# A mixture-of-experts block on one core: expert weights queued in another order, and batch 0's gates through a small table of their own

## The chip, the cores and the metric

The kernel runs on one core of a Trainium2 chip. The metric is the device time of one execution in microseconds. One core has TensorE (PE in the profile, its weight loads PEld), VectorE (DVE), ScalarE (ACT), GpSimd (POOL) and SyncE (SP), which issues transfers and computes nothing.

## The reference

Four batches of 512 tokens with 256 features. Six rows per batch (sa, ca, ga, sb, cb, gb) come from a small matmul on `silu(c)`. A state mixer stands where attention would, then a mixture of eight experts, of which each token uses two:

```python
h = layernorm(x) * (1 + ca) + sa
x = x + ga * (tanh(h @ B.T) @ C.T + D * h)
h = layernorm(x) * (1 + cb) + sb                  # called h2 in the kernel
logits = h @ gate_w.T                             # 8 experts
mult, sel = route(logits)                         # two experts, each with a gate
act = silu(h @ w1[e].T) * (h @ w3[e].T)           # 512 wide
out = x + gb * sum over the 2 chosen e of mult_e * (act @ w2[e].T)
```

## The kernel before

**First part.** Batch by batch (b = 0 to 3) DVE takes the statistics of x (`statistics`, `normalize`), PE transposes and multiplies, ACT scales (`modulate`, `state`), and DVE adds the result to x (`residual`) and takes the second statistics. POOL computes the reciprocal roots (`power1`, `power2`), and multiplies and shifts the second normalized rows in two instructions per batch, `scale_h2(b)` (L435) and `shift_h2(b)` (L441), with rows of `mod_all`. `mod_all` holds sb, 1 + cb and gb of all batches in every partition: SP writes 12 KB of `mod_row` to DRAM (L376) and reads them back into all 128 partitions (L378). ACT writes `xhat2` (`normalize2`) and PE takes the logits from it. The engines run their own programs in the written order and meet at semaphores.

**Routing.** DVE picks the two best experts of every token (`choose`, `distances`, then `combine_weights` for the gates). Tokens are gathered by expert into tiles of 128, called slots. The first eight slots (units 0 to 7, one expert each) hold tokens of batch 0 alone, so that they can start before the other batches are routed; units 8 to 15 hold three tiles each of all batches; four extra tiles take what is left. For the first slots, DVE makes one-hot rows of the slot numbers, multiplied by the token's number (`first_slots`, L1094), PE multiplies them with `pick` (`first_table`, L756), and DVE reads the rows to fetch and the rows to add to from the result (`first_rows`, L1101 to L1105, one semaphore at the end).

**Gather.** `h2_dram` has a row of 520 numbers per token: h2, gb and the eight combine weights. SP stores h2 (`store_h2`) and gb (L384); POOL stores the weights of batch 0 (L478), waits for h2 of batch 0, all gb rows and these weights, and gathers 128 rows per slot with an indirect transfer (`fetch`, L450). `gate_y` (L1198) on DVE multiplies the expert's output with the gate column and the gb columns of the gathered rows; POOL adds the product to the output in DRAM (`add_back`, L462), each one after the one before has landed. The gathered rows lie in a ring of nine buffers over `wmod` and `mod_all`.

**Order of SP's queue.** After the inputs come the mod rows, expert 0, x1 of batch 0 (the residual, stored to the output), gb, expert 1, h2 and x1 of the next batches, experts 2 and 3, and so on. SP works through it in order, and a wait holds up all behind it. An expert is two transfers, 1.5 MB in all.

**Units.** PE transposes a unit's rows, ACT copies them (`copy_rowsT`), PE multiplies with w1 and w3 (`up`, L840), ACT takes the silu, DVE the product (`act_step`, L1191), PE multiplies with w2 (`down`, L852). PE's program has `transpose_rows` of unit 0 behind `logits(2)`. DVE waits for `h2_scaled` of all four batches ahead of unit 1's part, since `y_gated` uses the memory of `xhat2`; the count of slots of the other batches (`extra_counts`, eight small instructions from L1118) stands between unit 0's `gate_y` and unit 1's `act_step`.

Of the kernel before, what the change touches and what calls it, by code (L numbers as in the profile page):

```python
# [5 lines left out]
P = 128  # L6
# [67 lines left out]
def build(nc, x_in, bT_in, c_in, dT_in, gw_in, w_in, cond_in, wmod_in, const_in, out):  # L74
    ctx = ExitStack()
    with ctx:
# [3 lines left out]
        def sem(name):  # L80
            return ctx.enter_context(nc.semaphore(name))

        h2_dram = nc.dram_tensor("h2_gb_comb_rows", (TOKENS, HROW), F32, kind="Internal").ap()
        mod_dram = nc.dram_tensor("mod_rows", (BATCH, 3 * D), F32, kind="Internal").ap()
# [52 lines left out]
        below = sb("below", TOPK * R)  # L137
        scale = sb("scale", TOPK * R)
        keep = sb("keep", TOPK * R)
        expo = sb("expo", TOPK * R)  # L140
# [10 lines left out]
        first_hot = sb("first_slot_times_token", NB * P, F16)  # L151
# [38 lines left out]
        assert ROWS_LOW * HROW <= 2 * KD * MROW and (RING - ROWS_LOW) * HROW <= BATCH * MROW  # L190
        rows = [wmod[:, n * HROW:(n + 1) * HROW] for n in range(ROWS_LOW)] + \
            [mod_all[:, n * HROW:(n + 1) * HROW] for n in range(RING - ROWS_LOW)]
# [27 lines left out]
        first_tab_ps = bank[1][:, 0:E]  # L220
        rank_ps = bank[7][:, 0:TE + E]
# [57 lines left out]
        h2_stored = [sem(f"h2_rows_stored{b}") for b in range(BATCH)]  # L279
        gb_stored = sem("gb_rows_stored")  # L280
        x1_stored = sem("x1_stored_to_output")
        comb_stored = [sem(f"combine_weights_stored{b}") for b in range(BATCH)]
# [8 lines left out]
        first_from_ready = sem("first_rows_to_fetch_ready")  # L291
        rank_ready = sem("ranks_psum_ready")
# [4 lines left out]
        from_ready = sem("rows_to_fetch_ready")  # L297
        table_ready = sem("extra_tile_tables_ready")
# [37 lines left out]
        def _(sp):  # L336
# [11 lines left out]
            def store_x1(b):  # L348
                sp.wait_ge(x1_ready, 2 * b + 2)
                sp.dma_start(x_rows(out, b, 1), tiles(x, b, 1)).then_inc(x1_stored, 16)  # L350

            def store_h2(b):
                sp.wait_ge(h2_ready, b + 1)
                sp.dma_start(h2_dram[b * SEQ:(b + 1) * SEQ, 0:D].rearrange("(j p) d -> p j d", p=P),
                             tiles(h2, b % 2, 1)).then_inc(h2_stored[b], 16)

            def store_combine(b):
# [17 lines left out]
            sp.wait_ge(modrow_done, 1)  # L375
            sp.dma_start(mod_dram, mod_row[0:BATCH, MROW:2 * MROW]).then_inc(mod_stored, 16)  # L376
            sp.wait_ge(mod_stored, 16)
            sp.dma_start(mod_all[:, :], mod_dram.rearrange("(a b) c -> a (b c)", a=1).to_broadcast((P, BATCH * MROW)))\  # L378
                .then_inc(mod_spread, 16)
            load_expert(0)  # L380
            store_x1(0)
            sp.wait_ge(mod_spread, 16)
            for b in range(BATCH):
                sp.dma_start(h2_dram[b * SEQ:(b + 1) * SEQ, D:2 * D].rearrange("(j p) d -> p j d", p=P),  # L384
                             mod_all[:, b * MROW + 2 * D:(b + 1) * MROW].unsqueeze(1).to_broadcast((P, PB, D)))\
                    .then_inc(gb_stored, 16)
            load_expert(1)
            store_h2(0)
            store_x1(1)
            load_expert(2)  # L390
            load_expert(3)
            store_x1(2)
            store_h2(1)
            load_expert(4)
            store_x1(3)
            load_expert(5)
            store_combine(1)
            store_h2(2)
            load_expert(6)
            store_combine(2)  # L400
            load_expert(7)
# [4 lines left out]
        def _(pool):  # L406
# [23 lines left out]
            def scale_h2(b):  # L430

                pool.wait_ge(xhat2_ready, PB * (b + 1))
                if b >= 2:
                    pool.wait_ge(h2_stored[b - 2], 16)
# [8 lines left out]
            def fetch(s):  # L443
# [5 lines left out]
                source = h2_dram[0:SEQ, :] if s < E else h2_dram  # L449
# [45 lines left out]
            for s in range(4, E):  # L495
                fetch(s)
# [876 lines left out]
```

## Time and profile before

| | |
|---|---|
| time, median of 3 executions | 293.25 us (291.6 to 294.9) |
| profiled execution, its own time | 291.23 us |
| its span in the trace | 289.4 us |
| PE busy | 258.9 us |
| mean granted clock of PE over the span | 0.948 |

Times in the rows below are microseconds from the start of the span. A timeline row has start, busy time, engine, line, operation, what is written and read, the number of instructions, and in brackets the idle time before it and what ended it. "SPq" is SP's queue: its busy time is that of issuing the transfer, not of the transfer.

### The profile page before, as it was taken

To read this page: it belongs to the slowest core of one execution; us is meant where nothing else is said; L and a number is where in the kernel's file an instruction comes from. 1 tells how busy PE (TensorE), PEld (TensorE's weight loads), DVE (VectorE), ACT (ScalarE), POOL (GpSimd) and SP (SyncE) were. 2 spreads that over 40 slices of the span, in tenths; PEclk is the share of its full clock that TensorE was granted. 3 is DMA by queue.
4 is the path that set the end of the run, shared out by engine and by line. 5 is a ranking of instruction groups with operands and counts; after the bars stand their busy time and mean duration, and the time that the engine had idled before them with its cause. 6 is when DMAs were issued, how large, how long until landed. Compare 5 with 4: busy or idle time off the path is not lost.

```text
span 289.4 us, 3628 instructions
## 1 busy us (share of the span) xinstructions
PE 258.9 (89%) x1298; PEld 191.8 (66%) x1298; DVE 116.1 (40%) x393; ACT 69.8 (24%) x133; POOL 122.3 (42%) x100
## 2 busy tenths in 40 slices
PE   8998899449999995999999999999999999989820
PEld 2476688448999994866767585767667585746510
DVE  2699689667859833122222221222222122211200
ACT  2344655244331110121211212021211201022300
POOL 1113954598404237250726446280826047512240
PEclk9999999558999999799999999999999999999985
DMA  6907999999972216432443516062433116421130
GB/s 235 345 5 266 354 375 400 402 408 395 345 208 23 37 18 136 124 60 69 53 114 36 129 18 127 22 99 66 58 109 36 19 20 139 72 28 18 18 40 5
DMA packets 21741, 39.30 MB, mean 136 GB/s; under 512 B 3780, under 2 KB 16980, under 8 KB 20568
## 3 DMA queue, kind: packets, MB, share of 16 engines
q0 software_dynamic: 8096, 14.32, 25.4%
q1 hardware_dynamic: 13624, 24.71, 24.0%
q8 instruction: 12, 0.20, 0.3%
q14 instruction: 9, 0.07, 0.1%
HBM read 27.94 MB, written 11.09 MB: 135 GB/s over the span
## 4 chain that ended last, share of the span: by engine, by line
PE 57%; POOL 2%; issue 1%; DMA 1%; DVE 1%; POOLq 0%; ACT 0%; DVEq 0%
PE bank L840 31%; PE bank L852 16%; PE bank L923 5%; PE bank L937 2%; PE bank L827 2%; DMA wmod<-h_gb_comb_rows,row_from 1%; POOL out L462 1%; PE bank L930 1%; POOL mod_all L450 0%; DVE xhat_odd L1198 0%; POOL wmod L450 0%; DVE xhat_odd L1191 0%; ACT work L652 0%; DVE x L1191 0%; POOLq L320 0%
## 5 line engine op out<-in xcount | busy, mean ns | idle before, releaser
L840 PE MATMUL bank<-work,experts 128*128 128x128 f32 (+1 forms) x512 | 117.5, 390 | 0.7 <-ACT work L617 0.7
L840 PEld LDWEIGHTS bank<-work,experts 128*128 128x128 f32 x512 | 80.9, 201 | 32.5 <-ACT work L617 1.0
L462 POOL DMA_INDIRECT out<-work,row_to x24 | 37.9, 1580 | 72.7 <-DVE work L1198 58.8
L852 PE MATMUL bank<-experts,x 128*128 128x256 f32 x192 | 42.9, 380 | 0.5 <-DVE x L1191 0.5
L852 PEld LDWEIGHTS bank<-experts,x 128*128 128x128 f32 x192 | 36.4, 190 | 7.1 <-DVE x L1191 0.7
L462 POOL DMA_INDIRECT out<-xhat_odd,row_to x12 | 18.9, 1578 | 40.9 <-DVE xhat_odd L1198 33.6
L1191 DVE TENSOR_TENSOR x<-first_slot_times_token,bank 128x384 f32<-128x384 f32 x16 | 8.9, 554 | 37.7 <-PE bank L840 37.7
L628 ACT ACTIVATE stateT<-bank 128x384 f32<-128x384 f32 (+1 forms) x22 | 11.4, 519 | 50.6 <-PE bank L840 41.8
L450 POOL DMA_INDIRECT wmod<-h_gb_comb_rows,row_from x20 | 19.6, 978 | 8.6 <-issue 5.2
L1191 DVE TENSOR_TENSOR x<-stateT,bank 128x384 f32<-128x384 f32 x16 | 8.9, 554 | 32.7 <-PE bank L840 32.7
L628 ACT ACTIVATE first_slot_times_token<-bank 128x384 f32<-128x384 f32 (+1 forms) x22 | 11.4, 519 | 41.7 <-PE bank L840 38.6
L450 POOL DMA_INDIRECT mod_all<-h_gb_comb_rows,row_from x16 | 15.7, 979 | 4.9 <-issue 4.9
L620 ACT ACTIVATE work<-bank 128x384 f32<-128x384 f32 x8 | 3.9, 490 | 48.6 <-PE bank L827 48.6
L852 PE MATMUL bank<-experts,work 128*128 128x256 f32 x64 | 15.1, 379 | 0.0
L923 PE MATMUL bank<-experts,work 128*128 x32 | 14.7, 602 | 0.5 <-issue 0.2
L414 POOL TENSOR_TENSOR rstd<-var_eps,minus_half 128x4 f32<-128x4 f32 x4 | 4.1, 1017 | 20.8 <-DVE var_eps L988 20.8
L827 PE MATMUL bank<-const,wmod 128*128 128x128 f32 x40 | 6.9, 288 | 6.6 <-DMA wmod<-h_gb_comb_rows,row_from 6.6
L852 PEld LDWEIGHTS bank<-experts,work 128*128 128x128 f32 x64 | 11.6, 191 | 1.5
L1198 DVE SCALAR_TENSOR_TENSOR work<-bank,wmod 128x256 f32<-128x256 f32 x14 | 6.8, 482 | 14.0 <-PE bank L852 14.0
L712 PE MATMUL bank<-attn_w,stateT 128*128 128x256 f32 x32 | 9.8, 390 | 2.5 <-ACT stateT L550 2.5
L734 PE MATMUL bank<-gw,work 128*128 128x8 f32 x64 | 9.2, 280 | 3.1 <-DVE best L1045 3.1
L734 PEld LDWEIGHTS bank<-gw,work 128*128 128x128 f32 x64 | 9.1, 227 | 3.3 <-issue 3.3
(165 smaller groups left out, 287.7 us busy)
## 6 DMA issues: line engine op xcount, KB each, us to landing
experts<-w_in SPq DMA_DIRECT2D x8, 1024.0 KB, 10.2
experts<-w_in SPq DMA_DIRECT2D x8, 512.0 KB, 10.7
out<-x SPq DMA_DIRECT2D x4, 512.0 KB, 11.5
h_gb_comb_rows<-mod_all SPq DMA_DIRECT2D x4, 512.0 KB, 9.2
h_gb_comb_rows<-h SPq DMA_DIRECT2D x4, 512.0 KB, 8.6
wmod<-wmod_in SPq DMA_DIRECT2D x2, 768.0 KB, 5.3
mod_all<-mod_rows SPq DMA_DIRECT2D x1, 1536.0 KB, 6.5
x<-x_in SPq DMA_DIRECT2D x2, 512.0 KB, 5.1
```

The costliest lines, as they stand in the source:

```text
L450: pool.indirect_dma_start(rows[h], None, source, bass.IndirectOffsetOnAxis(ap=row_from[:, c:c + 1], axis=0))\
L462: pool.indirect_dma_start(out, bass.IndirectOffsetOnAxis(ap=row_to[:, c:c + 1], axis=0), y_gated[s % YRING], None, compute_op=ALU.add)\
L628: act.activation(silu[st % 2][:, 0:width], up1_ps[st % 2][:, 0:width], ACT.Silu).then_inc(silu_ready, 1)
L712: pe.matmul(o[:, c0:c0 + D], stateT[:, q * P:(q + 1) * P], c_ga[:, b * D:(b + 1) * D], start=True, stop=False)
L734: last = pe.matmul(logit_ps[:, q * E:(q + 1) * E], h2T[:, k * SEQ + q * P:k * SEQ + (q + 1) * P], gw[:, k * E:(k + 1) * E], start=(k == 0) ...
L827: last = pe.transpose(to, rows[s % RING][:, k * P:(k + 1) * P], ident)
L840: last = pe.matmul(ps[st % 2][:, n * u.width:(n + 1) * u.width], w[:, c0:c0 + P], rowsT[u.number % 2][:, k * u.width:(k + 1) * u.width], s ...
L852: last = pe.matmul(y_ps[s % 2][:, 0:D], actT(u)[:, k * u.width + t * P:k * u.width + (t + 1) * P], w[:, c0:c0 + D], start=(k == 0), stop=( ...
L923: last = pe.matmul(ps[st % 2][:, :], rowsT[s % 2][:, k * P:(k + 1) * P], w[:, bass.ds(off + m + k * I, I)], start=(k == 0), stop=(k == KD ...
L937: last = pe.matmul(y_ps[s % 2][:, 0:D], actT_first[0][:, k * P:(k + 1) * P], w[:, bass.ds(off + W2 + k * D, D)], start=(k == 0), stop=(k = ...
L1191: dve.tensor_tensor(to, silu[st % 2][:, 0:width], up3_ps[st % 2][:, 0:width], ALU.mult).then_inc(act_ready, 1)
L1198: dve.scalar_tensor_tensor(y_gated[s % YRING], y_ps[s % 2][:, 0:D], gate_col, r[:, D:2 * D], ALU.mult, ALU.mult).then_inc(y_gated_ready, 1)
```

## The change

- **SP's order.** Experts 0, 1 and 2 follow the inputs at once. Then x1 of batch 0, experts 3 and 4, h2 of batch 0, expert 5 and x1 of batch 1. Then SP waits until ACT has copied unit 0's transposed rows (`rowsT_ready`), and only then come x1 of batches 2 and 3, the gb rows, h2 of batch 1, expert 6, weights, expert 7 and the rest.
- **mod rows.** POOL issues the two transfers of the mod rows, and waits for the first between `power1(1)` and `power1(2)`. The gb rows go from DRAM to DRAM.
- **Batch 0's rows.** h2 of batch 0 is stored twice, once into a compact `first_dram` of 256 numbers a row. The first eight slots are gathered from there, without gb and gates.
- **Batch 0's gates.** `first_gate_values` splits the gates into two f16 parts, PE multiplies them with the one-hot rows (`first_gate_table`, ahead of `logits(2)`), and DVE sums the two parts (`first_gate_rows`). gb of batch 0 is read from `mod_all`. The one-hots no longer hold the token number; `first_tokens` multiplies it into `pick`.
- **Earlier table.** `first_table` stands between the halves of `attn(3)`. `rows_of` is cut into `rows_from` and `rows_to` with a semaphore each. `combine_weights` is cut into `gates` and the rest, with two sets of buffers.
- **POOL's order.** Behind `power2(2)` come the wait for the rows to fetch and for `first_dram`, `fetch(0)` to `fetch(3)`, `power2(3)`, `fetch(4)`, and only then `shift_h2(1)` and `scale_h2`, `shift_h2` of batches 2 and 3. The waits for the gb rows, the weights and all x1 move to units 6 and 8.

```diff
@@ SP @@
-            sp.wait_ge(modrow_done, 1)
-            sp.dma_start(mod_dram, mod_row[0:BATCH, MROW:2 * MROW]).then_inc(mod_stored, 16)
-            sp.wait_ge(mod_stored, 16)
-            sp.dma_start(mod_all[:, :], mod_dram.rearrange("(a b) c -> a (b c)", a=1).to_broadcast((P, BATCH * MROW)))\
-                .then_inc(mod_spread, 16)
             load_expert(0)
+            load_expert(1)
+            load_expert(2)
             store_x1(0)
-            sp.wait_ge(mod_spread, 16)
+            load_expert(3)
+            load_expert(4)
+            store_h2(0)
+            load_expert(5)
+            store_x1(1)
+            sp.wait_ge(rowsT_ready, 1)
+            store_x1(2)
+            store_x1(3)
             for b in range(BATCH):
...
+                sp.dma_start(h2_dram[b * SEQ:(b + 1) * SEQ, D:2 * D],
+                             mod_dram[b:b + 1, 2 * D:MROW].to_broadcast((SEQ, D))).then_inc(gb_stored, 16)
             store_h2(1)
+            load_expert(6)
+            store_combine(0)
             store_combine(1)
+            load_expert(7)
             store_h2(2)
...
@@ POOL @@
             power1(1)
+            pool.wait_ge(modrow_done, 1)
+            pool.dma_start(mod_dram, mod_row[0:BATCH, MROW:2 * MROW]).then_inc(mod_stored, 16)
+            pool.wait_ge(mod_stored, 16)
+            pool.dma_start(mod_all[:, :], mod_dram.rearrange("(a b) c -> a (b c)", a=1).to_broadcast((P, BATCH * MROW)))\
+                .then_inc(mod_spread, 16)
             power1(2)
...
             power2(2)
-            pool.wait_ge(combine_ready, 1)
-            pool.dma_start(h2_dram[0:SEQ, 2 * D:HROW].rearrange("(j p) e -> p j e", p=P),
-                           combine[:, 0:R].rearrange("p (j e) -> p j e", e=E)).then_inc(comb_stored[0], 16)
-            shift_h2(1)
             pool.wait_ge(first_from_ready, 1)
-            pool.wait_ge(h2_stored[0], 16)
-            pool.wait_ge(gb_stored, 16 * BATCH)
-            pool.wait_ge(comb_stored[0], 16)
+            pool.wait_ge(first_h2_stored, 16)
             fetch(0)
             fetch(1)
+            fetch(2)
+            fetch(3)
             power2(3)
+            fetch(4)
+            shift_h2(1)
             scale_h2(2)
...
@@ PE @@
-            attn(3)
-            first_table()
+            attn(3, first_table)
             logits(1)
             transpose_xhat2(2)
+            first_gate_table()
             logits(2)
@@ DVE @@
+            def first_gate_values():
+                values = first_gates[:, :].rearrange("p (n v) -> p n v", v=2 * E)
+                link(dve.tensor_copy(first_high[:, :], gate[:, :]))
+                link(dve.tensor_tensor(first_rest[:, :], gate[:, :], first_high[:, :], ALU.subtract))
+                link(dve.tensor_scalar(first_low[:, :], first_rest[:, :], 2048.0, None, ALU.mult))
+                dve.tensor_tensor(values[:, :, 0:E], by_expert(pick[:, 0:TOPK * R]),
+                                  first_high[:, :].unsqueeze(2).to_broadcast((P, NB, E)), ALU.mult)
...
             choose(0)
+            first_tokens()
             distances(0)
             first_slots()
+            dve.wait_ge(first_tab_ready, 1)
+            rows_from(0, E, first_tab_ps, first_from_ready)
+            rows_to(0, E, first_tab_ps, first_to_ready)
+            residual(3, (0,))
+            gates(0)
+            first_gate_values()
+            residual(3, (1,))
             combine_weights(0)
-            residual(3, (0,))
-            first_rows()
-            residual(3, (1,))
+            first_gate_rows()
             choose(1)
```

## Rows read from the trace of the kernel before

**Rows 1.** Page: span, TensorE's busy time, granted clock in 40 slices of 7.2 us.

```profile
span 289.4 us, 3628 instructions
...
PE 258.9 (89%) x1298; PEld 191.8 (66%) x1298; DVE 116.1 (40%) x393; ACT 69.8 (24%) x133; POOL 122.3 (42%) x100
...
PEclk9999999558999999799999999999999999999985
```

**Rows 2.** Busy time by 2 us windows: PE, PEld, DVE, ACT, POOL, clock, DMA share, GB/s.

```profile
14.00:16.00 2.00, 2.00 (x11) 1.05 (x9) 2.00 (x9) 0.98 (x3) 0.00 (x0) 1.00 0.03 9
...
34.00:36.00 2.00, 1.75 (x12) 1.67 (x13) 0.10 (x1) 2.00 (x5) 1.92 (x3) 1.00 1.09 375
...
60.00:62.00 2.00, 0.08 (x1) 0.08 (x2) 1.90 (x4) 0.00 (x0) 1.87 (x2) 0.50 0.99 385
...
68.00:70.00 2.00, 2.00 (x20) 2.00 (x20) 1.94 (x4) 0.09 (x1) 1.73 (x2) 1.00 1.08 351
```

**Rows 3.** Chain of work that ended last, around unit 8 (start, length, what).

```profile
107.38 1.54 POOL out L462
...
115.58 0.53 PE bank L827 x2
```

**Rows 4.** Timeline, 48 to 63 us: the first gather and its waits.

```profile
48.42 2.37 POOL L441 TENSOR_TENSOR h<-h,mod_all 128x1024 f32<-128x1024 f32 x1
...
48.76 2.06 DVE L1103 TENSOR_SCALAR empty<-token,const 128x8 f32<-128x8 f32 x1
...
53.74 3.55 PE L734 MATMUL bank<-gw,work 128*128 128x8 f32 x16 [3.11 <-DVE best L1045]
...
53.96 1.07 POOL L450 DMA_INDIRECT wmod<-h_gb_comb_rows,row_from  x1 [3.17 <-DMA h_gb_comb_rows<-combine]
...
61.92 0.69 PE L827 MATMUL bank<-const,wmod 128*128 128x128 f32 x2 [4.62 <-DMA wmod<-h_gb_comb_rows,row_from]
...
62.64 0.38 ACT L617 ACTIVATE work<-bank 128x256 f32<-128x256 f32 x1 [2.75 <-PE bank L827]
```

**Rows 5.** Timeline, 20 to 46 us: mod rows, POOL's multiplications, first slots.

```profile
20.64 0.34 SPq L376 DMA_DIRECT2D mod_rows<-mod_row  x1
...
22.27 0.36 SPq L378 DMA_DIRECT2D mod_all<-mod_rows  x1
...
30.34 2.37 POOL L435 TENSOR_TENSOR h<-work,mod_all 128x1024 f32<-128x1024 f32 x1
...
34.22 0.20 POOL L422 TENSOR_TENSOR shift<-minus_mean,rstd 128x4 f32<-128x4 f32 x1
...
40.28 1.45 ACT L544 ACTIVATE work<-bank,mod_col 128x512 f32<-128x512 f32 x2 [2.88 <-PE bank L669]
...
41.42 0.19 DVE L1053 CAST chosen<-best_at 128x8 f32<-128x8 uint32 x1
...
43.50 0.17 DVE L1089 TENSOR_SCALAR first_count<-bank 128x8 f32<-128x8 f32 x1 [0.58 <-PE bank L749]
...
44.09 1.87 DVE L1094 TENSOR_SCALAR first_slot_times_token<-iota_h,first_slot,const 128x128 f16<-128x128 f16 x8
```

**Rows 6.** Timeline, 64 to 82 us: last multiplication on POOL, unit 1.

```profile
64.67 2.38 POOL L435 TENSOR_TENSOR h<-xhat_odd,mod_all 128x1024 f32<-128x1024 f32 x1
...
79.32 0.69 DVE L1191 TENSOR_TENSOR work<-first_slot_times_token,bank 128x512 f32<-128x512 f32 x1 [0.46 <-PE bank L840]
...
80.81 1.89 PE L852 MATMUL bank<-experts,work 128*128 128x256 f32 x8
```

**Rows 7.** DMA issues of the first 90 us: median us from issue to landing.

```profile
mod_all<-mod_rows SPq DMA_DIRECT2D x1, 1536.0 KB, 6.5
...
wmod<-h_gb_comb_rows,row_from POOLq DMA_INDIRECT x5, 7.3
...
h_gb_comb_rows<-combine POOLq DMA_DIRECT2D x1, 16.0 KB, 5.7
```

**Rows 8.** The same view of the whole span.

```profile
wmod<-h_gb_comb_rows,row_from POOLq DMA_INDIRECT x20, 3.6
```

More of the change, by code:

```diff
@@ L136, in build @@
         pick = sb("pick", BATCH * TOPK * R, F16)
-        below = sb("below", TOPK * R)
+        below = [sb(f"below{n}", TOPK * R) for n in range(2)]
         scale = sb("scale", TOPK * R)
-        keep = sb("keep", TOPK * R)
-        expo = sb("expo", TOPK * R)
+        keep = [sb(f"keep{n}", TOPK * R) for n in range(2)]
+        expo = [sb(f"expo{n}", TOPK * R) for n in range(2)]
         expo_sum = sb("expo_sum", NB)
@@ L189, in build @@
         ROWS_LOW = 5
-        assert ROWS_LOW * HROW <= 2 * KD * MROW and (RING - ROWS_LOW) * HROW <= BATCH * MROW
+        assert ROWS_LOW * HROW <= 2 * KD * MROW and MROW + (RING - ROWS_LOW) * HROW <= BATCH * MROW
         rows = [wmod[:, n * HROW:(n + 1) * HROW] for n in range(ROWS_LOW)] + \
-            [mod_all[:, n * HROW:(n + 1) * HROW] for n in range(RING - ROWS_LOW)]
+            [mod_all[:, MROW + n * HROW:MROW + (n + 1) * HROW] for n in range(RING - ROWS_LOW)]
+        first_gb = mod_all[:, 2 * D:MROW]
         WIDE = LATER_TILES * P
@@ L494, in _ @@
             pool.wait_ge(h2_ready, BATCH)
-            for s in range(4, E):
+            for s in range(5, E):
                 fetch(s)
-            pool.wait_ge(x1_stored, 16 * BATCH)
+            pool.wait_ge(first_x1_stored, 16)
+            pool.wait_ge(first_to_ready, 1)
             for u in plan:
@@ L502, in _ @@
                     pool.wait_ge(from_ready, 1)
-                    for b in range(1, BATCH):
+                    pool.wait_ge(gb_stored, 16 * BATCH)
+                    for b in range(BATCH):
                         pool.wait_ge(h2_stored[b], 16)
@@ L572, in exponentials @@
                 act.wait_ge(below_ready, b + 1)
-                act.activation(expo[:, :], below[:, :], ACT.Exp, scale=-1.0).then_inc(expo_ready, 1)
+                act.activation(expo[b % 2][:, :], below[b % 2][:, :], ACT.Exp, scale=-1.0).then_inc(expo_ready, 1)
             act.wait_ge(row_a_ready, 1)
@@ L702, in state_in, with attn @@
                 last.then_inc(state_ps_ready, 1)
-            def attn(b):
+            def attn(b, between=None):
                 pe.wait_ge(diag_ready, b + 1)
@@ L718, in attn @@
                         last.then_inc(attn_ready, 1)
+                    if q == 1 and between:
+                        between()
             def transpose_xhat2(b):
@@ L755, in first_table, with first_gate_table @@
                 for n in range(NB):
-                    last = pe.matmul(first_tab_ps, first_hot[:, n * P:(n + 1) * P], pick[:, n * E:(n + 1) * E],
+                    last = pe.matmul(first_tab_ps, first_hot[:, n * P:(n + 1) * P], first_token[:, n * E:(n + 1) * E],
                                      start=(n == 0), stop=(n == NB - 1))
                 last.then_inc(first_tab_ready, 1)
+            def first_gate_table():
+                pe.wait_ge(first_gates_ready, 1)
+                pe.wait_ge(first_to_ready, 1)
+                for n in range(NB):
+                    last = pe.matmul(first_gate_ps, first_hot[:, n * P:(n + 1) * P],
+                                     first_gates[:, n * 2 * E:(n + 1) * 2 * E], start=(n == 0), stop=(n == NB - 1))
+                last.then_inc(first_gate_ps_ready, 1)
             pe.wait_ge(warm_set, 1)
```

114 lines of the change are left out of this document (71 added, 43 removed).

## The prediction

> **What bounds the kernel now.** I read the page first [rows 1]: PE is busy for 258.9 of 289.4 us, so a gain can only come where PE stands still or runs slowly. The clock row shows one such place, slices 7 to 9 (51 to 72 us). The chain of waits [rows 3] starts late; from the first tile of unit 8 at 115.58 it is PE at its own pace to the end, and ahead of that it goes through the add-back and the gathers on POOL, which follow unit 5's output. So what the first units save or lose is handed on one for one, and the question is how far unit 1 moves. The windows [rows 2] show the stretch: no traffic at 14 to 16 us, 375 GB/s at 34 and 385 at 60, PE idle with its clock at half (1.2 of 2.4 GHz) at 60, at full level again by 68. The timeline [rows 4] says why: the gather of unit 0 is issued at 53.96 behind the weights' transfer, and PE takes its rows at 61.92 after 4.62 us of waiting. The profiled execution took 291.23 us, 2.0 under the median of 293.25; I work out shifts in its trace and take them off the median.
>
> **The gather.** Removed from its path are POOL's store of the weights, the gb rows and the stuck 2.06 us instruction of `first_rows` [rows 4]. The one-hots ended at 44.09 + 1.87 = 45.96 [rows 5]. With the table between the halves of `attn(3)` the rows to fetch stand some 0.65 us later, at 46.6, and the first gather can be issued at about 47 instead of 53.96: 7 us earlier. It lands 3.6 us after issue in quiet traffic [rows 8] or 7.3 in busy [rows 7], so at 51 to 55.
>
> **But PE can't take it then.** `transpose_rows` of unit 0 stands behind `logits(2)`, which waits for DVE's `choose(1)` (3.11 us before 53.74, [rows 4]). Ahead of `choose(1)` DVE had 53.74 - 45.96 = 7.8 us of work. The change takes 1.9 of that out (2.06 for an instruction of 0.19, [rows 4, 5]) and adds the wait for the table (0.65), five instructions of `first_gate_values` and two of `first_gate_rows`, linked, at 0.2 each (the size of [rows 5]'s 0.19): 7.8 - 1.9 + 0.65 + 1.4 = 8.0; with 0.1 for semaphores 8.1. `first_tokens` (0.2) goes into the 0.58 us that DVE waited before L1089 [rows 5]. The eight matmuls of the gate table go into PE's wait. `logits(2)` takes 3.55 us at the half clock, and half that at the full one; PE is idle ahead of it for nearly as long as before, so I take 3.55. Then come the transposes (0.69, [rows 4]) and ACT's copy (0.38, [rows 4]): unit 0's rows are copied at 45.96 + 8.1 + 3.55 + 0.1 + 0.69 + 0.38 = 58.8, if nothing ahead of 45.96 moves. Unit 0 would start some 3 to 4 us earlier, not 7.
>
> **What moves ahead of it.** POOL now issues the mod rows. SP's pair took 22.27 - 20.64 = 1.63 us from store to next issue [rows 5]. On POOL, beside three experts' weights, the store is bounded by 1.63 below and by the 5.7 of the only other small store from POOL in traffic [rows 7]; a store of four rows is nearer to the first, and with 1 us of issue I take 3.5: 24.4. The spread of 1.5 MB took 6.5 us with nothing beside it [rows 7]. The gathers lost a factor 7.3 / 3.6 = 2 to traffic [rows 7, 8]; so the spread is bounded by 6.5 and 13. Its rows are 12 KB against the gathers' 2 KB and lose less per row; I take 9: it lands at 34.4 (32 to 38.5 at the ends) and not just before 30.34. POOL then runs `scale_h2(0)` 34.4 to 36.8, `power2(1)` to 38.5 (it ended 4.1 after the start of `scale_h2(0)`, [rows 5]), `shift_h2(0)` to 40.8, `scale_h2(1)` to 43.2. ACT's `normalize2(1)` covers 1024 columns in four pieces (`modulate(3)` needs 1.45 us for as many in two, [rows 5]; 2.1 is my estimate) and ends at 40.6, and `modulate(3)` (40.28, [rows 5]) slips by 0.3. Worse, `choose(0)` now meets `shift_h2(0)` and `scale_h2(1)`. DVE instructions between SBUF operands stick until such a POOL instruction ends: L1103, of eight columns, took 2.06 us and ended within 0.03 us of the POOL instruction that began at 48.42 [rows 4]. L1053 at 41.42 would stick until 43.2, and behind it the picks, the ranks and `first_slots`: 43.50 [rows 5] turns into about 44.9. So the one-hots and all that follows are 1.4 us later: unit 0's rows copied at 60.2.
>
> **The wait that takes the place of the one removed.** SP now stands until unit 0's rows are copied, 60.2. Only behind that come x1 of batches 2 and 3, four gb transfers and h2 of batch 1, seven of 512 KB. `scale_h2(3)` overwrites the buffer that h2 of batch 1 is stored from, and waits for that store. 7 x 0.524 = 3.67 MB at 350 to 375 GB/s (the rate when rows of 1 KB were flowing, [rows 2]) take 9.8 to 10.5; with 0.4 of issue and 1.6 of completion [rows 5] the store lands 12.4 us after the pause, at 72.6. A DRAM-to-DRAM row is not in the trace; I take the rate of the others, and half of it as the other end (2.1 MB, 6 us more). `scale_h2(3)`, at 64.67 before [rows 6], then runs 72.6 to 75.0, `shift_h2(3)` to 77.35. DVE waits for the first of them ahead of unit 1, and then `extra_counts` sticks beside the second: its first SBUF instruction ends at 77.4, seven more of 0.2 end at 78.8, `act_step(1)` (0.69, [rows 6]) ends at 79.5, and `down(1)` starts at 79.55 instead of 80.81 [rows 6]. PE alone could have been there at about 78 (unit 0 some 3 us earlier, and as much work behind it), so this wait decides.
>
> The rest: POOL starts its add-backs later, behind the late `shift_h2(3)`. They come one after another, and before, the one at 107.38 waited for unit 5's product and not for its forerunner [rows 3]; I take that slack to cover the delay and put what is left of it into the range. The new waits ahead of unit 8 are met by transfers issued at 73 or soon after, 30 us earlier, experts 6 and 7 among them. The gap in the traffic at 14 us is filled, and the pause makes another.
>
> **Sum.** 80.81 - 79.55 = 1.3 us gained: 293.25 - 1.3 = 292.0 (profiled execution 290.0).
>
> **The rivals.** *A shorter wall.* If PE's clock stays up at `logits(2)` (1.8 us less), or the mod rows spread by 32 us (1.4 us less), or the seven stores go at 400 GB/s (1.2 less), two of them make 3 us: 4 to 4.5 us gained, 289.0. For: [rows 2] show 385 GB/s with weights. Against: PE's idle time ahead of `logits(2)` is as long as the one in which the clock fell. *A late spread (slower).* If the spread loses the whole factor 2 of the gathers, it lands at 38.5. `power2(1)` ends at 42.6, `normalize2(1)` at 44.7 instead of in time for `modulate(3)`, `residual(2)` waits for `power2(1)` to read its buffer, and `choose(0)` sticks until 47.4: first slots 5.5 us later, the pause ends at 64.3, `down(1)` starts at 83.6, 2.8 later than before: 296.0. It costs time from a landing past about 36 us (first slots 2.7 later). *The gather doesn't matter*: it lands some 4 us before PE can take it; that is part of the forecast.
>
> **How the numbers follow.** Forecast 0.46 at 292.0 (290.5 to 294 by itself), shorter wall 0.28 at 289.0, late spread 0.17 at 296, half rate 0.09 at 298. The range reaches from 288.5 to 296.5: it leaves out the half rate and the far ends. A measurement of this kernel tells a change from none at about 1% (2.9 us). Faster by that is the shorter wall and a little of the forecast: 0.30. Slower is the late spread (half of it) and the half rate, with something for what I haven't seen: 0.19. The rest is 0.51.
>
> **What would show it.** The first gather is issued at about 48.5; `scale_h2(0)` at about 34; the cast of `choose(0)` long instead of 0.19; `logits(2)` behind `choose(1)` at about 55.5 with the clock at half; SP silent until about 60; `scale_h2(3)` behind the h2 store at about 72.6, PE waiting for `act_step(1)` ahead of `down(1)`. If `scale_h2(3)` stands before 69, or PE doesn't wait at unit 1, the wall was wrong and the gain is larger; if `scale_h2(0)` is past 36, the kernel is slower.

## The result, and the profile after

| | before | after |
|---|---|---|
| time, median | 293.57 us (291.6 to 294.9) | 314.96 us (312.88 to 315.93) |
| profiled execution, its own time | 291.23 us | 315.53 us |
| span | 289.4 us | 313.7 us |
| mean granted clock of PE | 0.948 | 0.919 |

The changed kernel takes 1.0725 times as long, with a 95% interval of [1.0641, 1.0809]. Here and below the ratios leave out runs in which the chip was in a slower state (one of old_queue's five, 296.32 us, and three of old_queue_unstuck's ten, 291.4 to 292.11), while the medians include them. The forecast was 292.0, and its range ended at 296.5: wrong in sign and far outside. The page of after, with the lines that answer to [rows 1] (slices of 7.8 us now):

```profile
span 313.7 us, 3659 instructions
...
PE   8999879659801999969999999999999999989920
...
PEclk9999989759965799978999999999999999999985
```

Slices 11 and 12 of the PE row, counted from 0 (86 to 102 us), are 0 and 1: PE does next to nothing there, and its clock falls to half. Before had no hole of that length. To see what the hole costs I cut both spans at the same two events, the start of `down(1)` and the end of the wait ahead of unit 8. Windows of after, columns as in [rows 2]:

```profile
0.00:100.40 100.40, 72.31 (x448) 54.11 (x448) 64.17 (x260) 35.84 (x63) 36.70 (x36) 0.86 0.76 250
100.40:138.10 37.70, 34.44 (x254) 31.29 (x254) 20.63 (x76) 4.91 (x10) 15.94 (x13) 0.91 0.38 76
138.10:313.70 175.60, 160.04 (x604) 109.64 (x604) 35.18 (x66) 29.00 (x60) 69.87 (x54) 0.96 0.34 61
```

and the same three stretches of before:

```profile
0.00:80.80 80.80, 68.53 (x440) 53.72 (x441) 60.56 (x254) 35.29 (x62) 39.71 (x37) 0.89 0.89 320
80.80:115.60 34.80, 31.39 (x257) 28.95 (x255) 20.32 (x74) 5.50 (x11) 12.95 (x10) 1.00 0.39 78
115.60:289.40 173.80, 158.96 (x604) 109.11 (x604) 35.19 (x66) 28.97 (x60) 69.60 (x54) 0.96 0.34 62
```

The first stretch is 19.6 us longer, the second 2.9, the third 1.8, together 24.3, the whole difference of the spans. The 2.9 are the clock: over the second stretch it is granted at 0.91 where before had 1.00, PE is busy 3.05 us longer, and `down(1)` takes 3.78 us for 1.89. Of the 1.8, some 0.8 are unit 8's first products (6.74 us in the chain for 5.91) and 0.7 the stretch behind the last products. So nearly all lies ahead of `down(1)`, where I had looked for it, and the chain can be followed back from there. Timeline of after, 93 to 101 us:

```profile
93.44 2.34 POOL L450 TENSOR_TENSOR h<-xhat_odd,mod_all 128x1024 f32<-128x1024 f32 x1 [25.84 <-DMA h_gb_comb_rows<-h]
...
95.88 0.48 DVE L1255 SCALAR_TENSOR_TENSOR work<-bank,first_gate,mod_all 128x256 f32<-128x256 f32 x1 [17.25 <-POOL h L450]
...
96.47 1.75 DVE L1176 TENSOR_SCALAR cnt_i<-left 128x8 int32<-128x8 f32 x1
...
99.68 0.69 DVE L1249 TENSOR_TENSOR work<-first_slot_hots,bank 128x512 f32<-128x512 f32 x1
...
100.42 3.78 PE L883 MATMUL bank<-experts,work 128*128 128x256 f32 x8 [15.40 <-DVE work L1249]
```

This is the wait that I had named: `scale_h2(3)` (L450 now) waits 25.84 us for the store of batch 1's h2, DVE waits for it, `extra_counts` sticks beside `shift_h2(3)`, and PE waits 15.40 for `act_step(1)`. From `scale_h2(3)` to `down(1)` I had worked out 6.95 us (72.6 to 79.55); it is 6.98. Only the start is wrong: 93.44 for 72.6, 20.8 us late. Where they come from stands in two earlier pieces. Timeline of after, 20 to 53 us:

```profile
21.18 0.77 POOL L484 DMA_DIRECT2D mod_rows<-mod_row  x1 [3.02 <-DVE mod_row L1055]
...
26.99 0.61 POOL L486 DMA_DIRECT2D mod_all<-mod_rows  x1 [5.05 <-DMA mod_rows<-mod_row]
...
39.60 2.36 POOL L450 TENSOR_TENSOR h<-work,mod_all 128x1024 f32<-128x1024 f32 x1 [6.51 <-DMA mod_all<-mod_rows]
...
46.83 1.02 DVE L1084 CAST chosen<-best_at 128x8 f32<-128x8 uint32 x1
...
52.44 1.10 POOL L465 DMA_INDIRECT wmod<-batch_h_rows,row_from  x1 [3.30 <-DVE row_from L1153]
```

The mod rows land at 39.6, past the far end (38.5) of my bounds, and `scale_h2(0)` starts 9.3 us later than in [rows 5]; past 36, the prediction had said, the kernel is slower. The cast of `choose(0)` sticks beside POOL as forecast (1.02 us for 0.19), and the first gather goes out at 52.44 instead of 48.5. Then 59 to 77 us:

```profile
59.19 3.55 PE L757 MATMUL bank<-gw,work 128*128 128x8 f32 x16 [2.58 <-DVE best L1076]
...
59.48 1.01 POOL L465 DMA_INDIRECT wmod<-batch_h_rows,row_from  x1 [0.15 <-issue]
...
59.84 5.44 DVE L1085 TENSOR_TENSOR pick<-const,best_at 128x64 f16<-128x64 f32 x1
60.51 2.38 POOL L456 TENSOR_TENSOR h<-h,mod_all 128x1024 f32<-128x1024 f32 x1
...
62.59 0.67 PE L858 MATMUL bank<-const,wmod 128*128 128x128 f32 x2
62.82 2.37 POOL L450 TENSOR_TENSOR h<-work,mod_all 128x1024 f32<-128x1024 f32 x1
...
65.27 2.34 POOL L456 TENSOR_TENSOR h<-h,mod_all 128x1024 f32<-128x1024 f32 x1
65.31 2.32 DVE L1088 TENSOR_TENSOR both<-pick 128x32 bf16<-128x32 f16 x1
...
68.03 0.26 ACT L594 ACTIVATE expo<-below 128x64 f32<-128x64 f32 x1 [6.60 <-DVE below L1098]
...
68.19 0.37 ACT L638 ACTIVATE work<-bank 128x256 f32<-128x256 f32 x1
...
68.58 0.95 SPq L366 DMA_DIRECT2D out<-x  x2
...
69.57 6.92 SPq L406 DMA_DIRECT2D h_gb_comb_rows<-mod_rows  x4
...
76.53 1.53 SPq L372 DMA_DIRECT2D h_gb_comb_rows<-h  x1
```

Read it from the bottom. SP is silent until 68.58, because its pause ends with ACT's copy at 68.19. The rows to copy were transposed by 63.26, but in ACT's program `exponentials(1)` stands ahead of the copy, and waits for DVE's distances of batch 1, which are stuck beside three long instructions of POOL (`shift_h2(1)`, `scale_h2(2)`, `shift_h2(2)`). Then the seven transfers take from 68.58 to 93.44. The DMA issues of the first 110 us, as in [rows 7]:

```profile
h_gb_comb_rows<-mod_rows SPq DMA_DIRECT2D x4, 512.0 KB, 13.3
...
mod_all<-mod_rows POOLq DMA_DIRECT2D x1, 1536.0 KB, 12.5
...
mod_rows<-mod_row POOLq DMA_DIRECT2D x1, 12.0 KB, 5.5
```

And two windows of 2 us, ahead of and within the hole:

```profile
76.00:78.00 2.00, 1.56 (x14) 1.56 (x15) 1.83 (x19) 0.39 (x1) 0.00 (x0) 1.00 0.49 57
...
86.00:88.00 2.00, 0.00 (x0) 0.00 (x0) 0.00 (x0) 0.00 (x0) 0.00 (x0) 1.00 1.01 303
```

In the first window, with gb rows flowing, the core moves 57 GB/s, where I had reckoned with 350 to 375. It is the slowest one: the windows from 72 to 84 us lie between 57 and 230. In the second, PE stands, and 303 GB/s flow again.

### The profile page after: what moved, and what is told of

It is laid out like the page before. It is cut to its first block, busy times and chain, and to the rows that moved or that the text cites. A ratio compares the mean times of both kernels' runs of the same rounds, so it can differ in the third digit from the quotient of the medians.

```text
span 313.7 us, 3659 instructions
## 1 busy us (share of the span) xinstructions
PE 266.8 (85%) x1306; PEld 195.0 (62%) x1306; DVE 120.0 (38%) x401; ACT 69.8 (22%) x133; POOL 122.5 (39%) x101
## 4 chain that ended last, share of the span: by engine, by line
PE 53%; issue 2%; DMA 1%; POOL 1%; DVE 1%; POOLq 0%; ACT 0%; DVEq 0%
PE bank L871 29%; PE bank L883 14%; PE bank L954 5%; PE bank L968 2%; PE bank L858 2%; DMA wmod<-h_gb_comb_rows,row_from 1%; PE bank L961 1%; POOL out L477 0%; POOL mod_all L465 0%; DVE xhat_odd L1255 0%; POOL wmod L465 0%; DVE xhat_odd L1249 0%; ACT work L673 0%; DVE x L1249 0%; POOLq L336 0%
## 5 line engine op out<-in xcount | busy, mean ns | idle before, releaser
L871 PE MATMUL bank<-work,experts 128*128 128x128 f32 (+1 forms) x512 | 118.9, 394 | 4.1 <-ACT work L638 4.1
L871 PEld LDWEIGHTS bank<-work,experts 128*128 128x128 f32 x512 | 81.8, 203 | 36.7 <-ACT work L638 4.8
L883 PE MATMUL bank<-experts,work 128*128 128x256 f32 x64 | 17.0, 414 | 15.4 <-DVE work L1249 15.4
L883 PEld LDWEIGHTS bank<-experts,work 128*128 128x128 f32 x64 | 12.7, 208 | 17.5 <-DVE work L1249 15.6
L1249 DVE TENSOR_TENSOR x<-first_slot_hots,bank 128x384 f32<-128x384 f32 x16 | 8.9, 554 | 38.0 <-PE bank L871 38.0
L649 ACT ACTIVATE first_slot_hots<-bank 128x384 f32<-128x384 f32 (+1 forms) x22 | 11.4, 520 | 42.6 <-PE bank L871 39.4
L465 POOL DMA_INDIRECT wmod<-h_gb_comb_rows,row_from x15 | 14.6, 973 | 4.6 <-issue 4.6
L450 POOL TENSOR_TENSOR h<-xhat_odd,mod_all 128x1024 f32<-128x1024 f32 x2 | 4.7, 2346 | 25.8 <-DMA h_gb_comb_rows<-h 25.8
L465 POOL DMA_INDIRECT mod_all<-h_gb_comb_rows,row_from x13 | 12.9, 996 | 4.0 <-issue 4.0
L1255 DVE SCALAR_TENSOR_TENSOR work<-bank,first_gate,mod_all 128x256 f32<-128x256 f32 x6 | 2.9, 480 | 22.4 <-POOL h L450 17.2
## 6 DMA issues: line engine op xcount, KB each, us to landing
h_gb_comb_rows<-mod_rows SPq DMA_DIRECT2D x4, 512.0 KB, 13.3
mod_all<-mod_rows POOLq DMA_DIRECT2D x1, 1536.0 KB, 12.5
```

The lines of the kernel that those rows point to most:

```text
L450: pool.tensor_tensor(h2_tiles(b), xhat2[b % 2].rearrange("p (j d) -> p j d", d=D), row(b, 1), ALU.mult)\
L465: pool.indirect_dma_start(to, None, source, bass.IndirectOffsetOnAxis(ap=row_from[:, c:c + 1], axis=0))\
L649: act.activation(silu[st % 2][:, 0:width], up1_ps[st % 2][:, 0:width], ACT.Silu).then_inc(silu_ready, 1)
L871: last = pe.matmul(ps[st % 2][:, n * u.width:(n + 1) * u.width], w[:, c0:c0 + P], rowsT[u.number % 2][:, k * u.width:(k + 1) * u.width], s ...
L883: last = pe.matmul(y_ps[s % 2][:, 0:D], actT(u)[:, k * u.width + t * P:k * u.width + (t + 1) * P], w[:, c0:c0 + D], start=(k == 0), stop=( ...
L1249: dve.tensor_tensor(to, silu[st % 2][:, 0:width], up3_ps[st % 2][:, 0:width], ALU.mult).then_inc(act_ready, 1)
```

## The experiments

My theory after the result: the chain is pause (late by 8.4 us) plus seven slow transfers (24.86 us instead of 12.4), and the pause is late for two reasons, the late mod rows and `exponentials(1)` in front of the copy. The rivals: the late mod rows alone delay everything; the pause costs by itself, whatever is queued behind it; DRAM to DRAM is slow as such; the other half of the change (gates, compact rows, early table) loses time too. Each row compares with before on the same chip, with the 95% interval; the last two columns are the starts in the profiled execution, which is a single one (that of before took 291.23 us, below the median of 293.57), so differences of 1 or 2 us between rows say little there.

| kernel | us | ratio | `scale_h2(3)` | `down(1)` |
|---|---|---|---|---|
| before | 293.57 | 1 | 64.67 | 80.81 |
| after | 314.96 | 1.0725 [1.0641, 1.0809] | 93.44 | 100.42 |
| h2_before_gb | 304.70 | 1.0368 [1.0305, 1.0431] | 71.96 | 85.42 |
| gb_from_sbuf | 303.43 | 1.0322 [1.026, 1.0385] | 83.33 | 90.31 |
| gb_other_rows | 304.59 | 1.0378 [1.0298, 1.0457] | 84.30 | 91.29 |
| copy_before_exp | 309.15 | 1.0514 [1.0435, 1.0592] | 89.15 | 96.12 |
| pool_after_distances | 308.50 | 1.0513 [1.0455, 1.057] | 87.91 | 94.89 |
| spread_alone | 311.20 | 1.0565 [1.0526, 1.0605] | 92.25 | 99.22 |
| pause_to_landing | 303.50 | 1.0379 [1.0288, 1.0471] | 83.35 | 90.35 |
| no_pause | 298.55 | 1.0159 [1.0096, 1.0222] | 79.74 | 86.76 |
| no_pause_gb_sbuf | 296.62 | 1.0104 [1.0069, 1.0138] | 69.70 | 85.81 |
| old_queue | 291.99 | 0.9911 [0.988, 0.9941] | 62.20 | 81.95 |
| old_queue_copy_first | 293.87 | 1.0002 [0.9964, 1.004] | 62.34 | 81.99 |
| old_queue_unstuck | 289.56 | 0.9854 [0.9807, 0.99] | 62.62 | 77.89 |

**h2_before_gb: the store of batch 1's h2 first behind the pause.**

```diff
             sp.wait_ge(rowsT_ready, 1)
+            store_h2(1)
             store_x1(2)
...
-            store_h2(1)
             load_expert(6)
```

> The changed kernel with one line moved: behind the pause, the store of batch 1's h2 goes first, ahead of x1 and the gb rows. Theory one (the wall: scale_h2(3) waits for that store, which landed 24.8 us after the pause, behind the gb rows): the store lands some 4 us after the pause ends at 68.6, scale_h2(3) starts at about 73 instead of 93.4, PE no longer waits 15.4 us ahead of down(1), reaches it at about 85, and its clock doesn't fall there: 315 - 15.4 - 2.5 = 297 us. Theory two (the loss lies ahead of the pause, in the late mod rows and the stuck DVE, and PE would lose as much elsewhere, for instance at the gathers of units 5 to 7 or the add-backs): at most 5 us come back, 310 us or more.

It came between the two, at 304.70. `scale_h2(3)` no longer waits long, and `down(1)` starts within 0.5 us of what was expected. But the slow copy is still there, and the wait turns up in another place. From the timeline of h2_before_gb:

```profile
71.96 2.35 POOL L450 TENSOR_TENSOR h<-xhat_odd,mod_all 128x1024 f32<-128x1024 f32 x1 [4.18 <-DMA h_gb_comb_rows<-h]
...
95.99 1.57 POOL L477 DMA_INDIRECT out<-work,row_to  x1 [11.66 <-DMA out<-work,row_to]
```

and from its waits (engine, what, line, releaser: total us, times, longest):

```profile
POOL out L477 <- DMA out<-work,row_to: 27.6, 4, 11.7
...
PE bank L858 <- DMA mod_all<-h_gb_comb_rows,row_from: 9.9, 1, 9.9
```

The add-backs of the first units land late (in the first 110 us a median of 9.7 us for three of them, 4.7 for two in after). At that time the gb copies and experts 6 and 7 are on their way; that these are what slows them is my reading, no run separates it. POOL works in order, so unit 8's gather comes late, and PE waits 9.9 us there. A wait taken away at unit 1 came back at unit 8.

**gb_from_sbuf: the gb rows stored from `mod_all` instead of DRAM** (POOL waits for them before `fetch(5)`, which overwrites that memory).

```diff
-                sp.dma_start(h2_dram[b * SEQ:(b + 1) * SEQ, D:2 * D],
-                             mod_dram[b:b + 1, 2 * D:MROW].to_broadcast((SEQ, D))).then_inc(gb_stored, 16)
+                sp.dma_start(h2_dram[b * SEQ:(b + 1) * SEQ, D:2 * D].rearrange("(j p) d -> p j d", p=P),
+                             mod_all[:, b * MROW + 2 * D:(b + 1) * MROW].unsqueeze(1).to_broadcast((P, PB, D)))\
+                    .then_inc(gb_stored, 16)
...
             pool.wait_ge(h2_ready, BATCH)
+            pool.wait_ge(gb_stored, 16 * BATCH)
```

> The changed kernel with the four gb transfers read from mod_all in SBUF, as before the change, at the same place in the queue; POOL waits for them ahead of the gather of slot 5, which overwrites mod_all. If the DRAM-to-DRAM copy is what made the seven transfers behind the pause take 24.8 us, they take the 12.4 us of the forecast, scale_h2(3) starts at 81 instead of 93.4, down(1) at about 88: 302 us. If any store of 1 KB rows into the 2 KB rows of the table goes that slowly, nothing changes: 315 us.

Nearly as expected: from the pause's end at 68.95 to `scale_h2(3)` at 83.33 are 14.4 us for 24.86 (12.4 were expected), and the time falls by 11.5 us.

**gb_other_rows: DRAM to DRAM still, but 512 different rows of the same size** (the gb columns then hold rows of x). This tells whether the kind of transfer is slow or its source.

```diff
-                             mod_dram[b:b + 1, 2 * D:MROW].to_broadcast((SEQ, D))).then_inc(gb_stored, 16)
+                             x_in[b * SEQ:(b + 1) * SEQ, :]).then_inc(gb_stored, 16)
```

> The changed kernel with the four gb transfers still from DRAM to DRAM, 512 KB each into the same columns, but read from 512 different rows of x instead of one row 512 times (so the gathered gb columns hold other numbers; nothing else depends on them). If the one row that all read is what made the copy slow, the seven transfers behind the pause take about 13 us instead of 24.8, scale_h2(3) starts at 82, 303 us as with the SBUF source. If a DRAM-to-DRAM copy of 1 KB rows is slow whatever it reads, nothing changes: 314 to 316 us.

It falls with gb_from_sbuf. The DMA issues of gb_other_rows, first 110 us:

```profile
h_gb_comb_rows<-x_in SPq DMA_DIRECT2D x4, 512.0 KB, 7.7
```

7.7 us for 13.3, and 14.95 for all seven transfers (69.35 to 84.30), as many as from SBUF (14.4). So DRAM to DRAM is no slower than the others here; reading one row of 1 KB 512 times is. (The source is also another tensor. That tensor isn't slow as such: in spread_alone below, the 1.5 MB of the mod rows are read from it, in rows of 12 KB, 128 times each, in 6.5 us. More than that these runs don't tell apart.)

**copy_before_exp: ACT copies unit 0's rows ahead of `exponentials(1)`.**

```diff
+            copy_rowsT(plan[0])
             exponentials(1)
-            copy_rowsT(plan[0])
```

> The changed kernel with two steps of ACT swapped: the copy of unit 0's rows ahead of the exponentials of batch 1. In the changed kernel ACT waited 6.6 us for DVE's distances(1), which were stuck beside POOL, and so ended the pause at 68.6, 5 us after PE had unit 0's rows ready (63.3). If that order made the pause 5 us longer, the pause ends at about 63.7, and all behind it comes 4.9 us earlier: 310 us. If the stuck DVE holds unit 0 or the stores anyway, under 1.5 us: 313.5 us or more.

Right: the copy stands at 63.36 instead of 68.19, `scale_h2(3)` at 89.15, and 5.8 us of the time are gone.

**pool_after_distances: POOL begins its three long instructions only when batch 1's distances are done.** The same 5 us by another way, and a test of what held DVE.

```diff
             fetch(4)
+            pool.wait_ge(below_ready, 2)
             shift_h2(1)
```

> The changed kernel with one wait more on POOL: shift_h2(1), and so the three multiplications behind it, wait until DVE's distances of batch 1 are done. If DVE's L1085 and L1088 (5.44 and 2.32 us, at 0.2 us of work each) are stuck only by POOL's three multiplications in a row, they take 0.2 us, the exponentials of batch 1 and the copy of unit 0's rows come at about 63.5 instead of 68.2, and the time is 310 us; choose(2) may then stick in their place, which costs nothing behind the wall. If they are stuck by something else (the gathers' descriptors, for instance), nothing changes: 315 us.

The timeline of pool_after_distances:

```profile
58.53 1.01 POOL L465 DMA_INDIRECT wmod<-batch_h_rows,row_from  x1 [0.15 <-issue]
...
58.89 0.22 DVE L1086 TENSOR_TENSOR pick<-const,best_at 128x64 f16<-128x64 f32 x1
59.14 0.17 DVE L1089 TENSOR_TENSOR both<-pick 128x32 bf16<-128x32 f16 x1
...
62.35 0.38 ACT L639 ACTIVATE work<-bank 128x256 f32<-128x256 f32 x1 [1.72 <-PE bank L859]
```

The two instructions take 0.39 us instead of 7.76, the copy follows the transposes at once, and 6.5 us are gone, 1.5 more than expected. POOL issues a gather beside them here as in after (58.53 and 59.48), so it isn't the gather that holds DVE.

**spread_alone: SP holds the experts back until the mod rows have landed.**

```diff
+            sp.wait_ge(mod_spread, 16)
             load_expert(0)
             load_expert(1)
```

> The changed kernel with SP's first experts held until the mod rows are spread, so that POOL's two transfers run with no traffic beside them. In the changed kernel the small store took 5.5 us and the spread 12.5, and scale_h2(0) began at 39.6. If the traffic made them slow, scale_h2(0) begins at about 32, the rows to fetch stand at about 47.5 instead of 52, unit 0's rows are copied some 5 us earlier and all behind the pause too: 310 us. If the slowness is POOL's queue itself, scale_h2(0) stays past 37: 314 us or more.

The time fits (311.20 for 310), the path doesn't. The DMA issues of spread_alone are quick again, as before the change:

```profile
mod_all<-mod_rows POOLq DMA_DIRECT2D x1, 1536.0 KB, 6.5
...
mod_rows<-mod_row POOLq DMA_DIRECT2D x1, 12.0 KB, 2.7
```

So it was the traffic of the experts' weights that doubled both times, and not POOL as the issuer. `scale_h2(0)` starts at 30.90. But the experts now all crowd ahead of the store of batch 0's h2, and the gain is lost there; from the timeline:

```profile
57.85 1.10 POOL L466 DMA_INDIRECT wmod<-batch_h_rows,row_from  x1 [15.87 <-DMA batch_h_rows<-h]
```

The first gather is issued 5.4 us later than in after, and the copy that ends the pause comes only 1.9 earlier (66.25).

**no_pause: the wait taken out of SP's queue.**

```diff
             store_x1(1)
-            sp.wait_ge(rowsT_ready, 1)
             store_x1(2)
```

> The changed kernel without the wait of SP for unit 0's copied rows. If the pause is what makes the h2 store of batch 1 late, the x1 and gb transfers run from about 50 us, beside the gathers, and the store goes out as soon as shift_h2(1) is done (62.9): scale_h2(3) at about 70 to 75, 296 to 299 us, although the gathers then take 7 us instead of 4. If the order of the stores matters and not the pause (the gb rows still hold up the h2 store by their slow copy), scale_h2(3) comes past 85 and the time is over 305 us.

The time is within the expectation: 16.4 us less than after. The path was a little longer than I had thought: the store of h2 is issued at 62.88, still behind the slow gb rows, and `scale_h2(3)` starts 16.9 us later, at 79.74 instead of 70 to 75. The wait ahead of `down(1)` nearly goes away, and the clock hardly falls there:

```profile
86.76 1.99 PE L882 MATMUL bank<-experts,work 128*128 128x256 f32 x8 [1.35 <-DVE work L1248]
```

**no_pause_gb_sbuf: no_pause and gb_from_sbuf together** (SP waits for the mod rows in the pause's place, since they are now read from SBUF).

> The changed kernel with both: no pause, and gb read from mod_all in SBUF. The pause alone took 16 us off, the SBUF source 11; if they are two causes of one late store, they don't add up: the h2 store of batch 1 goes out when shift_h2(1) is done (62.7) and lands by 68, scale_h2(3) starts by 68 instead of 79.7 without the pause alone. PE reaches down(1) at about 84 with or without it, so 296 to 297 us: what is left over 293.8 is the late mod rows and the stuck DVE. If each were a cause by itself, the time would be under 292 us.

296.62, as expected: 18.3 us less than after. The store of h2 is issued at 62.89, as in no_pause, and `scale_h2(3)` follows 6.8 us later for 16.9: the slow copy again. The two parts alone took off 16.4 and 11.5, so they don't add up: pause and slow copy are two lengths of one wait, and what remains once `scale_h2(3)` is early (69.70) is bound by something else. The remaining 2.7 us over before aren't in old_queue (below), where the mod rows are early; here `scale_h2(0)` starts at 38.87. That fits the late mod rows, but the order of the experts differs between the two as well, so it isn't shown.

**pause_to_landing: the pause ends when the first gather has landed**, not when its rows are copied.

```diff
-            sp.wait_ge(rowsT_ready, 1)
+            sp.wait_ge(rows_loaded[0], 16)
```

> The changed kernel with SP's pause ended by the landing of the first gather instead of the copy of unit 0's rows on ACT. The gather, issued at 52.4, lands at about 56.5, 12 us before the copy. If the seven transfers behind the pause still take 24.8 us, the h2 store of batch 1 lands at 81 instead of 93.4, down(1) starts at about 88: 302 us. If they were slow because of what runs beside them at that time (the first units), they are faster or slower by more than 5 us, and the time differs from 302 by as much.

SP goes on at 57.69, `scale_h2(3)` follows 25.7 us later at 83.35, and 11.5 us are gone: a pause costs its end plus the transfers behind it, whatever ends it.

**old_queue: the other half of the change alone.** SP's queue of before with its mod rows (gb from SBUF), and the compact rows, the gate table, the early table and POOL's new order kept.

```diff
+            sp.wait_ge(modrow_done, 1)
+            sp.dma_start(mod_dram, mod_row[0:BATCH, MROW:2 * MROW]).then_inc(mod_stored, 16)
...
             load_expert(0)
+            store_x1(0)
+            sp.wait_ge(mod_spread, 16)
...
-            sp.wait_ge(rowsT_ready, 1)
```

> The second half of the change alone: gates through the small table, compact rows of batch 0, the early first table and POOL's new order, but SP's queue as before the change (mod rows by SP, expert 0, gb from SBUF, no pause), with the weights of batch 0 stored by SP; POOL waits for gb ahead of the gather of slot 5. If the queue's new order is what costs, scale_h2(0) is back at 30, the first gather at about 47, unit 0's rows are copied at about 59, scale_h2(3) follows the h2 store of batch 1 by 65 and the time is 290 to 292 us, under the kernel before. If the gate path itself costs (stuck DVE behind POOL's later multiplications, exponentials ahead of the copy), the time is 294 to 297 us.

291.99, as expected: the queue with its mod rows costs the 23.0 us between it and after. By the ratio this half gains 0.9%, but that rests on four runs; with the fifth, 296.32, the mean is 0.4% under before's. The traces don't show where a gain would lie: the first gather goes out at 47.14, close to the 47 of the first estimate, but the copy still waits for `exponentials(1)` until 62.51, so unit 0 gains next to nothing, and `down(1)` stands at 81.95, 1.1 us later than in the trace of before.

**old_queue_copy_first: the same with ACT's copy ahead of `exponentials(1)`** (the edit of copy_before_exp).

> The second half of the change with SP's queue as before (292.0), and on ACT the copy of unit 0's rows ahead of the exponentials of batch 1. PE had unit 0's rows ready at 57.6 and ACT copied them at 62.5, behind exponentials that waited for stuck DVE instructions. If that wait is what is left, unit 0 starts at 58.5 instead of 62.9; but its product then waits for the silu, which stands behind the exponentials of batch 2 and DVE's stuck distances(2), so 2 to 3 us come back: 289 to 290 us. If DVE alone sets the pace, 291.5 us or more.

Not the 289 to 290 that I had put first, but the other case, 293.87: no gain, and a ratio whose interval lies above that of old_queue. The copy moves from 62.51 to 56.64 and unit 0's first products with it, but `act_step(0)` doesn't move. The timeline of old_queue_copy_first:

```profile
62.40 2.36 DVE L1104 TENSOR_TENSOR scale<-logit_abs,best 128x64 f32<-128x64 f32 x1
...
64.80 2.38 DVE L1108 SCALAR_TENSOR_TENSOR keep<-scale,below 128x64 f32<-128x64 f32 x1
...
67.96 3.43 PE L759 MATMUL bank<-gw,work 128*128 128x8 f32 x16 [4.60 <-DVE best L1078]
...
71.63 0.69 DVE L1251 TENSOR_TENSOR work<-stateT,bank 128x512 f32<-128x512 f32 x1 [0.38 <-ACT stateT L651]
```

PE comes to `logits(3)` early, waits 4.60 us for `choose(2)`, which stands behind four stuck instructions of DVE (two of them shown), and then runs `logits(3)` in 3.43 us for 1.85 in old_queue; `act_step(0)` is at 71.63 for 71.59 in old_queue. DVE's stuck steps set the pace, not the copy.

**old_queue_unstuck: that, and POOL held back until batch 1's distances are done** (the edit of pool_after_distances).

> The kernel of the line above with POOL's shift_h2(1) held until distances(1) are done, so that DVE's steps of batch 1 aren't stuck. POOL's four multiplications behind it come 1 us later, and those of batch 2 are stuck as before. If the sticking of batch 1 costs anything beside the copy's place, 1 us under the line above: 288 to 289 us. If the sticking only moves to choose(2), the same as the line above within 0.5 us.

289.56, the fastest kernel of the study: 0.9854 [0.9807, 0.99] of before, and still 1.3% under it by the mean of all ten runs. The time lies 4.3 us under old_queue_copy_first, where the better of the two expectations had 1. The timeline of old_queue_unstuck:

```profile
63.99 1.85 PE L760 MATMUL bank<-gw,work 128*128 128x8 f32 x16
...
69.23 0.68 DVE L1252 TENSOR_TENSOR work<-stateT,bank 128x512 f32<-128x512 f32 x1
...
77.89 1.89 PE L886 MATMUL bank<-experts,work 128*128 128x256 f32 x8
```

`logits(3)` is 4 us earlier and at full clock, `act_step(0)` 2.4 us, `down(1)` 4.1 us earlier than in old_queue_copy_first, and 2.9 earlier than in [rows 6]. The edit of pool_after_distances without that of copy_before_exp wasn't run on this queue.

## Why the prediction was wrong, point by point

- **Where the time would go: right.** The wall is the one described, store of batch 1's h2, `scale_h2(3)`, DVE, `extra_counts` stuck, `act_step(1)`, `down(1)`, and its inner length was right to 0.03 us. That the early gather alone doesn't help is right too: issued at 52.44, it had landed long before PE took its rows at 62.59, behind `logits(2)` at half clock with 3.55 us.
- **"I take 9: it lands at 34.4": mis-sized.** The store took 5.8 us with its issue (21.18 to 26.99; I had 3.5), the spread 12.5. Both lie close to the far ends that I had worked out (5.7 and 13), and I had taken lower values. The reasons given, four rows only and rows of 12 KB, weren't reasons: spread_alone shows 2.7 and 6.5 without the weights beside them, a factor 2 for both. Thus the late spread, a rival at 0.17, happened, with its price: without `exponentials(1)` the rows would have been copied at 63.26 + 0.37 = 63.6 (63.7 in copy_before_exp), where the rival said 64.3. For this rival spoke the sentence that I had cited from the Trainium skill (DMA: Bandwidth & Descriptors, Queues, rings and completion order), turns by packet between queues: by it the landing was some 37, and 39.6 agrees better with it than with my 34.4. The runs show the factor, 2, and not that turns by packet are its reason.
- **"Then come the transposes (0.69, [rows 4]) and ACT's copy (0.38, [rows 4])": the step that failed by omission.** I had followed PE and DVE to the copy, and not looked at what stands ahead of it in ACT's own program. `exponentials(1)` does, and in the new order of POOL its input is stuck for 7.76 us. Between the transposed rows and the copy were 4.9 us that the sum hadn't. Copy_before_exp and pool_after_distances show it from both sides (5.8 and 6.5 us).
- **"3.67 MB at 350 to 375 GB/s": the largest error.** The seven transfers took 24.86 us for 12.4. I had seen that no row of the trace showed such a transfer, bounded it by half the rate (6 us more) at a chance of 0.09, and it went slower than half. I had put the doubt in the wrong place, too: not DRAM to DRAM is slow, but the one row as source. With other sources the seven took 14.4 (gb_from_sbuf) and 14.95 (gb_other_rows), so some 10 of the 12.4 us are the one row, and 2 to 2.5 are a rate taken too high.
- **The sum of the errors.** 60.2 was 68.57: 3.5 from the late mod rows, 4.9 from `exponentials(1)`. (The 3.5 are read from the chain; spread_alone brought the rows early, but lost the gain in another place, so no run shows them by themselves.) With 12.4 for the seven transfers this makes 20.8, the whole delay of `scale_h2(3)`, and 20.9 at `down(1)`. The 2.9 of the half clock weren't foreseen: the forecast had PE wait some 1.5 us there, and behind a wait of 1.35 in no_pause `down(1)` takes 1.99 us, behind one of 15.40 in after 3.78. Each of the three errors alone is more than the 1.3 us of the forecast gain; they fall on one wait, and so add.
- **"The new waits ahead of unit 8 are met": right in after, by luck.** In h2_before_gb PE waited 9.9 us there, behind late add-backs.
- **The half that may gain** was hidden under the queue: 0.9% alone by the ratio, 1.5% with two edits more. So the change did have something in it, but not as it was made. That old_queue came to 291.99 for my 292.0 is luck: the forecast rested on a `down(1)` 1.3 us earlier, and in the trace of old_queue it is 1.1 later.

## What to carry to other kernels

A pause in an in-order queue costs its end plus everything that is queued between it and the first transfer that somebody waits for; put that transfer first behind the pause, or the pause behind it, and follow the pause's signal through the program of the engine that gives it, with every instruction ahead. Where a transfer's kind isn't in the trace, above all one that reads a single small row again and again, take its bad end as likely, and look whether several such ends fall on the same wait. And where VectorE and GpSimd work side by side on SBUF, hold GpSimd's long instructions back by one wait until VectorE's short chain is through: here that was worth 4.3 us (old_queue_unstuck against old_queue_copy_first).

## What the runs showed of the hardware

- Four transfers of 512 KB, each reading one 1 KB row of DRAM 512 times, landed in 13.3 us (median from issue) and moved 57 GB/s in the window shown; with 512 distinct rows they landed in 7.7, from SBUF in 7.0 (gb_from_sbuf).
- A 12 KB store from POOL took 2.7 us ahead of the weights (spread_alone) and 5.5 beside them (after), the 1.5 MB spread 6.5 and 12.5: both double.
- A 64-column VectorE instruction with both inputs in SBUF took 5.44 us beside two GpSimd instructions of 128x1024 that follow each other (60.51 to 65.19), and the next one 2.32 beside the third; in pool_after_distances, with GpSimd held back, they took 0.22 and 0.17. The Trainium skill (SBUF — State Buffer, Who interferes with whom) has the loser of the shared ports blocked until the other's instruction ends. The trace agrees that it is blocked and not slowed, and adds that one wait can last through two: VectorE's instruction ended at 65.28, behind the second one, though the first had ended at 62.89. Why it is held already from 59.84, ahead of the recorded start of the first at 60.51, the runs don't show.
